# A mixture-of-experts layer: the load of the next expert's weights waits for the scatter of the expert that frees the buffer

## What was changed

SyncE's `down` gets a second wait: the load of expert x+5 is issued only when `down` of x has been computed and the scatter of x has landed. The last scatter of a stage is waited for elsewhere, as before. Nothing else changes.

```diff
             def down(m, x):
                 if x + NW < E:
                     w.wait_ge(*P_DN.at("d", m * E + x))
+
+                    w.wait_ge(*d_acc.at("out", m * E + x))
                     load(m * E + x + NW)
```

## What the kernel has to compute

```python
def _moe(x, topk_idx, topk_w, w1, w2, w3):      # E = 32, K = 4, H = 512, F = 256
    ...
    buf = jnp.zeros((E, CAP, H), x.dtype).at[flat_e, slot].set(x_rep, mode='drop')
    h = jax.nn.silu(jnp.einsum('ech,ehf->ecf', buf, w1)) * jnp.einsum('ech,ehf->ecf', buf, w3)
    ob = jnp.einsum('ecf,efh->ech', h, w2)
    y = ob[flat_e, jnp.minimum(slot, CAP - 1)]
    y = jnp.where(keep[:, None], y, 0.0)
    return (y.reshape(n, K, H) * topk_w[:, :, None]).sum(1)
...
x = x + attention(layernorm(x))
x = x + ffn(layernorm(x))       # mixture + shared expert
x = x + recurrence(layernorm(x))
x = x + ffn(layernorm(x))
```

## Where the time went without the edit

| | before |
|---|---|
| median of 3 runs | 1724.69 us |
| runs | 1724.8, 1724.69, 1719.53 us |
| the profiled execution, time | 1735.06 us |
| its span | 1732.8 us |
| granted TensorE clock, mean | 0.951 |
| PE busy | 1561.9 us (90%) |
| POOL busy | 582.3 us (34%) |
| DMA moved | 165.89 MB |
| scatters, median from issue to landing | 5.6 us (first stage), 5.5 us (second) |
| weight loads, 64 of 1 MB and 64 of 0.5 MB, median to landing | 7.0 and 8.0 us |

### One profiled run, no edit

One profiled execution on the slowest core, in us unless ns is written; L12 is line 12 of the kernel. 1 busy time (PEld: TensorE's weight loads), 2 busy tenths in 40 slices (PEclk: granted clock), 3 DMA queues, 4 the chain that ended last, 5 costly groups with the idle time before them and its releaser, 6 DMA issues.

```text
span 1732.8 us, 23654 instructions
## 1 busy us (share of the span) xinstructions
PE 1561.9 (90%) x8656; PEld 1114.7 (64%) x8656; DVE 861.5 (50%) x2436; ACT 488.0 (28%) x941; POOL 582.3 (34%) x1330
## 2 busy tenths in 40 slices
PE   4768999999999998988889999989999999899985
PEld 3657777777767676664457877735555565488764
DVE  4767777777877876535661111123374545411110
ACT  4744434443434332210001222212331200022221
POOL 1155555555656565510003343310000000134333
PEclk9779999999999998988999999999999999999998
DMA  8101111000000003211234978550000003369872
GB/s 273 37 28 22 22 20 24 22 23 19 20 19 19 19 19 100 73 36 56 79 128 134 303 263 253 166 175 0 25 12 37 37 13 143 124 214 302 277 237 54
DMA packets 132099, 165.89 MB, mean 96 GB/s; under 512 B 56870, under 2 KB 59430, under 8 KB 131728
## 3 DMA queue, kind: packets, MB, share of 16 engines
q1 hardware_dynamic: 111504, 144.30, 25.2%
q0 software_dynamic: 14336, 9.80, 3.1%
q10 hardware_dynamic: 6144, 10.29, 1.7%
HBM read 149.33 MB, written 38.80 MB: 109 GB/s over the span
## 4 chain that ended last, share of the span: by engine, by line
PE 43%; DMA 21%; issue 15%; DVE 11%; POOL 5%; ACT 4%; SPq 1%; POOLq 0%; ACTq 0%; DVEq 0%
DMA moe_out<-OB,slot 9%; DMA out_dram<-OB,slot 8%; PE PS L1356 7%; PE PS L469 5%; PE PS L635 4%; PE PS L608 3%; PE PS L1364 3%; PE PS L1446 2%; POOL uu L1187 2%; POOL ut L1185 2%; DVE cacc L891 2%; PE PS L1411 2%; DMA uu<-in_unit_dram 1%; PE PS L586 1%; DMA Bf<-moe_in,slot 1%
## 5 line engine op out<-in xcount | busy, mean ns | idle before, releaser
L1446 PE MATMUL PS<-BT,W 128*128 128x128 f32 x2048 | 245.4, 279 | 2.0 <-ACT BT L1505 1.8
L1446 PEld LDWEIGHTS PS<-BT,W 128*128 128x128 f32 x2048 | 239.4, 196 | 4.8 <-ACT BT L1505 3.9
L469 PE MATMUL PS<-XB,W 128*128 128x256 f32 x768 | 197.4, 410 | 30.2 <-ACT GT L717 9.6
L1735 DVE SCALAR_TENSOR_TENSOR eth<-eth,PS 128x256 f32<-128x256 f32 x64 | 27.0, 422 | 345.3 <-ACT eth L1511 345.3
L469 PEld LDWEIGHTS PS<-XB,W 128*128 128x128 f32 x768 | 151.8, 205 | 57.9 <-ACT eC L711 10.4
L1185 POOL TENSOR_TENSOR ut<-uu,nn 96x60 f32<-96x60 f32 (+24 forms) x496 | 147.2, 297 | 117.9 <-DMA uu<-in_unit_dram 83.5
L1356 PE MATMUL PS<-XNT,SW 128*128 128x512 f32 x384 | 173.5, 602 | 0.7 <-ACT OB L1517 0.7
L1187 POOL TENSOR_TENSOR uu<-uu,ut 96x60 f32<-96x60 f32 (+24 forms) x496 | 156.5, 315 | 38.9
L891 DVE SCALAR_TENSOR_TENSOR cacc<-raw,CW,cacc 128x256 f32<-128x256 f32 x288 | 121.4, 489 | 23.8 <-ACT cacc L700 15.7
L1356 PEld LDWEIGHTS PS<-XNT,SW 128*128 128x128 f32 x384 | 72.5, 194 | 83.8 <-issue 82.2
L1364 PE MATMUL PS<-SD,shT 128*128 128x512 f32 x256 | 122.7, 625 | 0.0
(11 more groups left out here) (285 smaller groups left out, 2580.3 us busy)
## 6 DMA issues: line engine op xcount, KB each, us to landing
W<-in_w_dram SPq DMA_DIRECT2D x64, 1024.0 KB, 7.0
W<-in_w_dram SPq DMA_DIRECT2D x64, 512.0 KB, 8.0
nn<-blocks SPq DMA_DIRECT2D x16, 384.0 KB
moe_in<-XN SPq DMA_DIRECT2D x17, 256.0 KB, 2.0
X<-in_x_dram SPq DMA_DIRECT2D x4, 1024.0 KB, 10.7
moe_out<-X SPq DMA_DIRECT2D x16, 256.0 KB, 2.5
X<-moe_out SPq DMA_DIRECT2D x4, 1024.0 KB, 8.9
out_dram<-X SPq DMA_DIRECT2D x16, 256.0 KB, 2.1
```

The lines of the kernel that those rows point to most:

```text
L469: ins = e.matmul(PS[:, PBANK[p], v * TB:v * TB + TB], W[:, k, ct * 128:ct * 128 + 128], XB[:, B % 3, k, :], start=k == 0, stop=k == 3)
L1446: ins = e.matmul(PS[:, bank, f * 128:f * 128 + 128], W13[:, y % NW, k, f * 128:f * 128 + 128], BT[:, x % 2, k, :], start=k == 0, stop=k == 3)
```

## On the chip

The edit cost 3.2% of the run time.

| | before | after |
|---|---|---|
| median | 1728.51 us (10 runs, 1719.53 to 1750.87) | 1784.73 us (10 runs, 1779.86 to 1791.05) |
| ratio after to before, 95% interval | | 1.0321 [1.0282, 1.036] |
| the profiled execution, time and span | 1735.06 and 1732.8 us | 1788.61 and 1786.5 us |
| PE busy | 1561.9 us | 1578.3 us |
| DMA moved | 165.89 MB | 165.91 MB |

The kernel is 56 us slower. The ratios with an interval are estimated from the single executions in the faster of two states, and can differ in the third digit from the quotient of the medians. From the issue of the first scatter of a stage to that of the last one, the first stage takes 227.9 us (938.7 to 1166.6) where it took 202.7 (938.7 to 1141.3), and the second 219.1 us (1562.4 to 1781.5) where it took 199.2 (1528.7 to 1727.9). These 45 us are most of the 53.7 us between the two spans.

What follows compares the result with a forecast made beforehand. It took the serial scatter chain to bound both expert stages, TensorE close behind. Longer periods, 1.5 and 1.8 us times 27 each, gave about 90 us, cut by a third to plus 60: 1785 us, range 1735 to 1825, slower 0.84.

Steps and rivals of the forecast that it cites:

- the scatter chain bounds the stage: Both expert stages: serial scatters, each issued about 0.85 us after the last landed, cover most; TensorE busy 151.28 of 160 us.
- the phase of the load costs, not its lateness: Both expert stages: 1.5 MB issued some 0.8 us ahead of the next scatter, met in full by 27 scatters a stage.
- five slots leave slack for the late weights: Expert weight loads: later by up to three scatters, but landing (7 to 8 us) and some 8 us work fit four periods.
- The time with the change: Scatter period in both expert stages after the change: 7.1 us plus 0.85, about 7.9 us.
- three scatters of the kernel before: Long scatters read as having the new phase: 7.22, 7.01 and 8.68 us, against a short 4.05 with a late load.
- The time before: Scatter period in the unchanged kernel: 6.4 us in the first expert stage, about 6.1 in the second.
- The sum, 90 us, cut to 60: Both expert stages: plus 1.5 times 27 and 1.8 times 27, about 90 us, less a third: plus 60 us.
- The cut of a third: Taken off the 90 us: matmul wait and mutual delay of loads partly given back, and few samples.
- The rival: Shared DMA engines carry the same bytes per expert; period stays 6.3 us, time 1722 us; no own chance given (faster 0.08).

## Review

### Why the prediction was right, and where its terms were off

**The cause of the slowdown.** The added wait ties the issue of each 1.5 MB load to the landing of a scatter, 0.78 us ahead of the next scatter. Until the load is nearly through, the DMA engines pass almost none of that scatter's packets: in the one looked at in detail the first came 4.82 us after the issue, where it came 2.16 us after it without a load, and in between about 510 packets of the load passed and none of the scatter's. Two scatters of the same experts, one without rows and one full, took 2.71 and 4.73 us with no load beside them and 6.17 and 7.59 us behind one. The scatters are one serial chain, so the two expert stages grow from 202.7 and 199.2 to 227.9 and 219.1 us. With the load moved behind the next scatter's issue the kernel took 1705.35 us, against 1784.73 with the change and 1727.73 before on that chip. With 0.5 MB less ahead of each scatter both kinds were 1.7 us shorter (medians of the first stage).

**That the scatter chain bounds the stage, with TensorE close behind: right.** The prediction took the scatters, each issued behind the landing of the last, for the chain that sets the stage. GpSimd's idle time ahead of the first stage's scatters rose by 25.3 us (124.8 to 150.1), and the stage by 25.2. How close TensorE stood showed where the scatters got short: with the load behind the scatter it was busy 159.12 of 160 us.

**That the phase of the load costs, not its lateness: right.** The prediction charged the issue just ahead of a scatter and took the later weights to be covered by slack. With the load tied to the landing of one scatter earlier, in the same phase, the stages together took 447.1 us for 447.0. The argument that five slots leave slack for the late weights held: TensorE did wait 59.8 us for weights after the change, but in a period that the scatter chain set anyway.

**The time with the change, 7.9 us a period (a scatter of 7.1 and 0.85 to the next issue): too long.** The mean period from scatter 0 to scatter 27 was 7.43 us in the first stage and 7.34 in the second. The figure came from three scatters of the kernel before, and the one that was in the right phase, 7.22 us behind a load issued 1.4 us ahead, moved 128 rows. Of the 25 scatters 2 to 26 of the first stage, 21 move under 100 rows and land in 6.28 us. The other two samples, 7.01 and 8.68 us, moved no rows, and their load was issued 0.57 and 0.40 us behind the scatter. By the 1.0 us from a load's issue to its first packet and the 2.2 us of a scatter, the load was still ahead of them, but in a later phase than the change makes, in which a scatter waits longer. They are no measure of a load issued 0.78 us ahead. How long a scatter is alone, 2.7 or 4.7 us by its rows, could be read in the tail of the stage and was not used.

**The time before, 6.4 and 6.1 us a period: too short.** Over all 27 periods it was 6.65 and 6.70 us. 6.4 is what the stretch of 160 us gives over the 25 scatters in it; but from the first of these (954.81) to the last (1114.75) there are 24 periods, of 6.66 us. No row shows the 6.1: scatters 2 to 23 of the second stage, 1544.87 to 1688.73, are 6.85 us apart.

**The sum, 90 us, cut to 60: right by luck.** By the measured periods it is 27 x 0.78 + 27 x 0.64 = 38 us, and with scatter 27, which has a load ahead of it too (7.58 us for 4.53 in the first stage), and the other scatters of the tails 45 us. The cut of a third had no row behind it. It happened to make up for part of two mis-sized terms, and the rest was met by what the sum left out: 7 us of the tails and, in the profile, 8.4 us between the stages. So the forecast of 1785 us met 1784.73 better than its terms deserve.

**The rival, that long scatters are only the price of the short ones and the period stays: wrong.** It took the DMA engines for the limit. Their share fell from 0.81 to 0.72 when load and scatter were tied together, and rose to 0.88 when the load came behind the scatter's issue. The rival reads the bytes per expert as the bound, but the issue behind a landing made a closed loop, in which load and scatter run one after the other, and the engines are idle from a landing until the next load's packets start (by the packet records none from 1039.5 to 1040.5 us, around the landing at 1039.77).

The Trainium skill, page "DMA: Bandwidth & Descriptors", section "Queues, rings and completion order", says that each DMA engine takes turns between its queues, but drains a whole packet of descriptors from one before it switches. The trace agrees in so far as packets of both queues passed side by side at the load's end (140 and 224 from 1038.0 to 1039.5 us); turns at a fine grain it does not show, since from 2.2 us after the scatter's issue on about 510 records of the load passed before the first of the scatter's. How many descriptors were in one such packet no run here shows.

**What is left open.** The stages explain 45 of the 53.7 us between the two profiled spans. The stretch between them was 8.4 us longer in the profile after. TensorE shows where from: between its last product with w2 in the first stage and its first in the second it took 407.2 us, at a mean granted clock of 0.95, for 399.9 us at 0.97 before, with the same 1500 matmuls. The wait alone does not bring it: it was 401.2 us with the wait one scatter earlier (kernel 50 us slower than before) and 400.0 with the wait in the first stage alone, both at 0.97, and 403.3 at 0.96 with 0.5 MB less ahead of each scatter. Each of these is one profiled execution, so what sets the clock there isn't settled.

With the load behind the scatter's issue the stages, from scatter to scatter, are 43 us shorter than before, the span of the profiled execution 36 us (1697.0 for 1732.8), and the median only 22. TensorE took 399.8 us between the stages there, as before. The gap of 14 us between span and median is one of executions: the profiled one of before took 7 us more than its median of 1727.73, and this one, 1699.13 us, was the fastest of four.

### What to carry to other kernels

When a large transfer and a small one on a serial chain share the DMA engines, the order in which they are issued decides the length of the chain: let the small one's packets come first, and tie the large one to the small one's issue, not to the landing before it. What counts is when the first packets come, not the issue alone: here 1.0 us after the issue of the load and 2.2 us after that of the scatter. A wait that "only delays a prefetch which has slack" also sets the prefetch's phase against everything that starts at the same event. To price it, sort the events of the old trace by their distance from the transfer and by their own size, and count over the whole stage.

### What was not expected of the hardware

- The scatter's packets were held back until the load was nearly through, 2.7 us beyond the 2.2 us that they need in any case. A scatter without rows lands in 2.7 us alone and in 6.2 us with the load some 0.8 us ahead.
- A scatter with no rows to write still takes 2.7 us of the chain, and small packets still pass the queue (224 with those of the gather behind it).
- Tying the load to the scatter's issue was better than leaving it free: 1705.35 us against 1727.73, although each expert pays 0.65 us for the memset on GpSimd. Its trace shows that row:

```profile
1023.97 0.64 POOL L1786 MEMSET pad<- 128x1 f32 x1
```
